# One dt-times-x product moved from GpSimd to VectorE, one gate moved by three slots, and one weighing moved from VectorE to GpSimd, in a selective-scan kernel on eight cores

## The diff under test

VectorE instead of GpSimd makes the second half of dt times x, after its work of slot 13, under a semaphore of its own. The gate of block 0 on VectorE goes from slot 15 to slot 18, and its item y0 on TensorE from slot 13 to slot 17; with that y0 stands behind dt0 and dt1 in the schedule, and the numbers of the items change: before xp, y0, dt0, dt1, dt2, dt3, r0, after xp, dt0, dt1, y0, dt2, dt3, r0. GpSimd weighs slot 30 as well, which VectorE weighed.

```diff
 SCHEDULE = {
...
-    "xp": (13, 15), "y0": (13, None), "dt0": (14, 16), "dt1": (14, 16), "dt2": (17, 18), "dt3": (19, 19),
+    "xp": (13, 15), "dt0": (14, 16), "dt1": (14, 16), "y0": (17, None), "dt2": (17, 18), "dt3": (19, 19),
     "r0": (20, 19), "out0": (20, 21), "t0": (21, 22), "t1": (23, 24), "y1": (24, None), "h22": (25, 25),
...
-GATE_AT = {8: 3, 15: 0, 22: 1, 30: 2}
-DTX_AT, LATE_DTX_AT, RESTART_AT = 31, 14, (31, 15)
+GATE_AT = {8: 3, 18: 0, 22: 1, 30: 2}
+DTX_AT, LATE_DTX_AT, RESTART_AT = 31, 13, (31, 15)
...
-POOL_AT = (2, 3, 6, 11, 14, 17, 20, 27)
+POOL_AT = (2, 3, 6, 11, 14, 17, 20, 27, 30)
...
 # ScalarE
                 def cut(t, h):
-                    act.wait_ge(dtx_ready, 2 * t + h + 1)
+                    act.wait_ge(late_dtx_ready if h else dtx_ready, t + 1)
...
 # VectorE
+                def make_late_dtx(t):
+                    dve.wait_ge(softplus_ready, t + 1)
+                    upto(dve, dbx_ready, SLOTS * t)
+                    nc.vector.tensor_tensor(pair(dtx, 1), pair(dt[t % 2], 1), pair(x[t % 2], 1), ALU.mult).then_inc(late_dtx_ready, 1)
...
                         if weigher(n) == "dve":
                             weigh(SLOTS * t + n)
+                        if n == LATE_DTX_AT:
+                            make_late_dtx(t)
...
 # GpSimd
-                def make_dtx(t, h):
+                def make_dtx(t):
                     pool.wait_ge(softplus_ready, t + 1)
-                    upto(pool, dbx_ready, SLOTS * (t - 1) + 16 * (h + 1))
-                    nc.gpsimd.tensor_tensor(pair(dtx, h), pair(dt[t % 2], h), pair(x[t % 2], h), ALU.mult).then_inc(dtx_ready, 1)
+                    upto(pool, dbx_ready, SLOTS * (t - 1) + 16)
+                    nc.gpsimd.tensor_tensor(pair(dtx, 0), pair(dt[t % 2], 0), pair(x[t % 2], 0), ALU.mult).then_inc(dtx_ready, 1)

                 def make_dbx(n):
                     t, j, g = n // SLOTS, n // GP % DB, n % GP
-                    if g == 0 and j % 2 == 0:
-                        pool.wait_ge(dtx_ready, 2 * t + j // 2 + 1)
+                    if g == 0 and j == 0:
+                        pool.wait_ge(dtx_ready, t + 1)
+                    if g == 0 and j == 2:
+                        pool.wait_ge(late_dtx_ready, t + 1)
...
-                        if n == LATE_DTX_AT:
-                            make_dtx(t, 1)
```

More of the change, by code:

```diff
@@ L412, in mambas @@
         b_loaded, c_loaded = ([sem(f"{n}_loaded{g}") for g in range(GP)] for n in "bc")
-        softplus_ready, dtx_ready, dt_cut = sem("softplus_ready"), sem("dtx_ready"), sem("dt_cut")
+        softplus_ready, dtx_ready, late_dtx_ready, dt_cut = sem("softplus_ready"), sem("dtx_ready"), sem("late_dtx_ready"), sem("dt_cut")
         decay_ready, dbx_ready = sem("decay_ready"), sem("dbx_ready")
@@ L1038, in _ @@
                     if first(t):
-                        make_dtx(t, 0)
+                        make_dtx(t)
                     for n in range(SLOTS):
@@ L1044, in _ @@
                             weigh(late)
-                        if n == LATE_DTX_AT:
-                            make_dtx(t, 1)
                         if not last(t) and n == DTX_AT:
-                            make_dtx(t + 1, 0)
+                            make_dtx(t + 1)
                     if last(t):
```

## The program it belongs to

```python
def _mamba(u, in_w, conv_w, conv_b, xp_w, dt_w, dt_b, A_log, Dp, out_w):
    x, z = jnp.split(u @ in_w.T, 2, axis=-1)              # D_INNER = 512 each
    ...
    x = jax.nn.silu(xc)                                   # xc: causal convolution of x, 4 taps
    xdbl = x @ xp_w.T                                     # dt rank 16, B 16, C 16
    dt = jax.nn.softplus(xdbl[..., :DT_RANK] @ dt_w.T + dt_b)
    dA = jnp.exp(dt[..., None] * A)
    dBx = (dt * x)[..., None] * Bm[:, :, None, :]
    # h = dA * h + dBx ;  y = sum over the 16 states of h * C
    y = ys + x * Dp
    y = y * jax.nn.silu(z)
    return y @ out_w.T
```

## The kernel as it stood

| | |
|---|---|
| median of 3 runs | 1405.13 us (1403.55 to 1449.05) |
| the profiled execution | 1406.75 us, span of its slowest core 1404.9 us (cores 1394.7 to 1404.9) |
| busy: PE, VectorE (DVE), ScalarE (ACT), GpSimd (POOL) | 78%, 81%, 73%, 81% of the span |
| chain that ended last, by engine | DVE 30%, ACT 27%, issue 14%, PE 13%, POOL 5% |
| VectorE's scans | 512 of 1773 ns, 904.9 us |
| VectorE's weighings | 304 of 690 ns, 209.7 us |
| VectorE idle before scans, released by ScalarE's decays | 91.5 us, of it 89.8 us before scans into hs (49 times, longest 4.0 us) |
| VectorE idle before scans, released by GpSimd's dbx | 40.2 us, once (the first scan) |
| GpSimd's dbx, weighings, dt times x | 512 of 1833 ns, 128 of 1240 ns, 32 of 1852 ns |

### Profiler output for the unedited kernel

How to read it: one execution, slowest core, us unless ns; L and a number is a source line. 1 busy time by engine, 2 the same in 40 slices (tenths; PEclk the granted TensorE clock), 3 DMA queues, 4 the chain that set the end, 5 groups by cost and what they waited for, 6 DMA issues and landing times.

```text
span 1404.9 us, 15403 instructions; the slowest of 8 cores (1394.7 to 1404.9 us)
## 1 busy us (share of the span) xinstructions
PE 1093.5 (78%) x4654; PEld 744.0 (53%) x4654; DVE 1134.0 (81%) x953; ACT 1021.8 (73%) x2050; POOL 1131.1 (81%) x681
## 2 busy tenths in 40 slices
PE   4877768788786878787787878788978888788565
PEld 3633445555555555565555555555646555555453
DVE  2410789898988889898889888998989898988993
ACT  0024686878778787878887788878788887887671
POOL 0001889898998989898989989898989899898990
PEclk9887889888898979898798989997999889897779
DMA  8242425060706043341506061443416070604202
GB/s 213 95 150 87 94 55 110 21 151 1 172 1 156 16 99 74 65 108 33 140 0 172 1 135 50 99 87 60 125 25 161 1 179 1 162 6 100 67 8 93
DMA packets 74514, 118.55 MB, mean 84 GB/s; under 512 B 7104, under 2 KB 55360, under 8 KB 74048
## 3 DMA queue, kind: packets, MB, share of 16 engines
q1 hardware_dynamic: 73344, 114.37, 33.4%
q10 hardware_dynamic: 1088, 3.21, 0.9%
HBM read 107.65 MB, written 9.90 MB: 84 GB/s over the span
## 4 chain that ended last, share of the span: by engine, by line
DVE 30%; ACT 27%; issue 14%; PE 13%; POOL 5%; DMA 2%; SPq 1%; DVEq 1%; ACTq 0%; POOLq 0%
DVE mamba_ps L954 21%; ACT mamba_ps L796 9%; DVE hs L954 7%; ACT hc L778 4%; POOL dbx L1023 4%; PE mamba_ps L569 3%; PE mamba_ps L577 2%; ACT hc L766 2%; DVE hc L961 2%; PE mamba_ps L702 2%; ACT x L839 2%; ACT L839 1%; ACT L847 1%; ACT L846 1%; PE mamba_ps L556 1%
## 5 line engine op out<-in xcount | busy, mean ns | idle before, releaser
L1023 POOL TENSOR_TENSOR dbx<-dtx,b_all 128x774 f32<-128x774 f32 x512 | 925.7, 1833 | 105.4 <-DVE hs L954 84.4
L954 DVE TENSOR_TENSOR_SCAN mamba_ps<-mamba_ps,dbx 128x779 f32<-128x779 f32 x384 | 678.0, 1773 | 45.2 <-POOL dbx L1023 40.2
L796 ACT ACTIVATE mamba_ps<-dt,w 128x392 f32<-128x392 f32 (+1 forms) x1024 | 559.8, 586 | 181.2 <-DVE hc L961 157.8
L702 PE MATMUL mamba_ps<-ident,hc 128*128 128x128 f32 x1728 | 272.9, 299 | 77.2 <-ACT ytr L859 56.0
L954 DVE TENSOR_TENSOR_SCAN hs<-mamba_ps,dbx 128x779 f32<-128x779 f32 x128 | 226.9, 1773 | 91.7 <-ACT mamba_ps L796 89.8
L702 PEld LDWEIGHTS mamba_ps<-ident,hc 128*128 128x128 f32 x1728 | 222.0, 154 | 142.0 <-ACT ytr L859 68.0
L961 DVE TENSOR_TENSOR hc<-mamba_ps,c_all 128x512 f32<-128x512 f32 x304 | 209.7, 690 | 41.1 <-DMA c_all<-bc_scratch 6.7
L569 PE MATMUL mamba_ps<-x,taps 128*128 128x392 f32 (+3 forms) x512 | 179.1, 493 | 6.8 <-ACT x L813 6.8
L1031 POOL TENSOR_TENSOR hc<-hs,c_all 128x512 f32<-128x512 f32 x128 | 158.7, 1240 | 1.0 <-DMA c_all<-bc_scratch 1.0
L569 PEld LDWEIGHTS mamba_ps<-x,taps 128*128 128x128 f32 x512 | 96.0, 195 | 65.8 <-ACT x L813 9.4
L556 PE MATMUL mamba_ps<-u,w 128*128 128x392 f32 x256 | 101.9, 534 | 34.9 <-ACT x L813 30.0
(11 more groups left out here) (94 smaller groups left out, 1077.7 us busy)
## 6 DMA issues: line engine op xcount, KB each, us to landing
b_all<-bc_scratch SPq DMA_DIRECT2D x128, 392.0 KB, 6.1
c_all<-bc_scratch SPq DMA_DIRECT2D x128, 256.0 KB, 8.8
utok<-u_image SPq DMA_DIRECT2D x16, 392.0 KB
y_scratch<-ytok SPq DMA_DIRECT2D x16, 256.0 KB, 2.3
w<-in_w SPq DMA_DIRECT2D x2, 1932.0 KB, 13.7
u_image<-uo SPq DMA_DIRECT2D x7, 448.0 KB, 2.7
xb<-in_x ACTq DMA_DIRECT2D x2, 896.0 KB, 23.7
part<-u_image SPq DMA_DIRECT2D x1, 1792.0 KB, 9.3
```

Source lines behind the costliest of these rows:

```text
L702: ins = nc.tensor.matmul(y_ps[:, c * 128:(c + 1) * 128], hc[n % HC_RING][:, e * NEEDED + c * 128:e * NEEDED + (c + 1) * 128], ident[:, :], ...
L796: ins = nc.scalar.activation(decay[g % 2][:, e * T:e * T + (T, LIVE)[e]], blk(dt[t % 2], j)[:, 0:(T, LIVE)[e]], ACT.Exp, scale=w[scan_of(t ...
L954: nc.vector.tensor_tensor_scan(dst, h, dbx[n % BX_RING][:, 0:T + LIVE], 0.0, ALU.mult, ALU.add).then_inc(scan_done, 1)
L1023: nc.gpsimd.tensor_tensor(view(dbx[n % BX_RING], 0, live), view(dtx, j * T, [[0, 2], [1, LIVE]]), view(b_all, 2 * g * T, live), ALU.mult). ...
```

## Timing with the edit

New time over old: 1.0128, so slower.

The changed kernel took 1424.51 us (median; before, beside it, 1406.93 us): 1.28% longer, ratio 1.0128 with a 95% interval of 1.009 to 1.0165. The forecast was 1404 us, 1393 to 1413.

A forecast was written before the change was run, and what follows sets the result against it. VectorE was taken to set the pace, except in three waits for ScalarE's decays. A free product, plus 10 us for the late gate and minus 10 us at slot 30 summed to about zero: 1404 us, 1393 to 1413 in 8 of 10 cases.

The forecast's parts named there:

- VectorE makes half of dt times x inside its wait for the decays of slot 14, free of cost: VectorE after slot 13: a product estimated at 0.97 us, ending near 719 inside a 3.50 us wait, costing nothing.
- The late gate holds r0's bank, and that costs 0.67 us a step: Ahead of softplus and slot 20: ScalarE takes the turned rows at about 732.18 instead of 731.51, 0.67 us later.
- what leaving slot 15 gives back: VectorE, slots 15 to 18: without the gate at slot 15 the weighings up to slot 18 come 0.32 us earlier.
- The sum for the stretch from slot 14 to slot 20, plus 10 us in 15 steps: Late gate holding r0's bank: 0.67 us in each of 15 steps, plus 10 us, in place of the 0.32 gain.
- GpSimd weighs slot 30, which saves 10 us: VectorE at slot 30, unbroken there: the slot shortens by 0.6 us, in 16 steps minus 10 us.
- the condition that the forecast had named for a slower outcome: Next step's slot 0: decays behind ScalarE's weighing of slot 28 hold the scan; slot 30's 10 us lost, 1415 us.

## Review

### Why the prediction was wrong

The main cause of the loss is the move of y0, the item that turns the output of block 0 back on TensorE, together with its gate on VectorE: with these two put back and the rest of the change kept, the kernel took 1399.7 us, against 1424.5 us for the changed kernel and 1406.8 us before. The move costs in two ways, which add up to 26.0 us in the stretch from slot 14 to slot 20 (15 steps, mean of eight cores).

The first is TensorE's clock. y0 had filled TensorE's wait for the rows that ScalarE copies for the dt items. Moved behind dt0 and dt1, it left TensorE idle there, for 0.74 us in most steps, a few us after a longer wait (2.7 to 2.85 us) behind which the granted clock had already been down. The clock then fell a second time in 97 of 120 steps, to a mean of 0.50 to 0.75 over the stretch from 5.5 to 9 us behind the scan of slot 14, and TensorE handed the dt items and the turned C rows (r0) late to ScalarE, whose softplus holds up the scan of slot 20. Three extra matmuls in that wait, whose results are thrown away, left the second fall in 3 of 120 steps and took the changed kernel from 1424.5 to 1409.1 us.

The second is a bank: y0's gate, now late, holds the bank that r0 needs. In a step at full clock that costs 0.93 us. Extra matmuls and a gate one slot earlier together gave 1397.2 us, below the 1406.8 us before.

The steps of the forecast, point by point:

- **VectorE makes half of dt times x inside its wait for the decays of slot 14, free of cost: right.** It was estimated at 0.97 us and took 0.97 us, inside the wait for the decays of slot 14, which fell from 3.50 to 2.63 us. With y0 and its gate put back, and the product and the ninth weighing kept, the kernel took 1399.7 us, a ratio of 0.9942 (0.9919 to 0.9965) to before.
- **The late gate holds r0's bank, and that costs 0.67 us a step: right in kind, too small.** In the steps at full clock the stretch from slot 14 to slot 20 went from 15.49 to 16.42 us, 0.93 us. Most of the difference is what leaving slot 15 gives back. I had put 0.32 us for it, from its start to the start of the next instruction; it is 0.08 us. Before, a slot with a gate takes 2.60 us (703.55 to 706.15) and the slot after it, without one, 2.52 us (706.15 to 708.67):

```profile
703.55 1.78 DVE L954 TENSOR_TENSOR_SCAN mamba_ps<-mamba_ps,dbx 128x779 f32<-128x779 f32 x1
705.24 0.41 DVE L941 TENSOR_TENSOR sz<-mamba_ps,sz 128x256 f32<-128x256 f32 x1
705.56 0.68 DVE L961 TENSOR_TENSOR hc<-mamba_ps,c_all 128x512 f32<-128x512 f32 x1
706.15 1.78 DVE L954 TENSOR_TENSOR_SCAN mamba_ps<-mamba_ps,dbx 128x779 f32<-128x779 f32 x1
708.07 0.69 DVE L961 TENSOR_TENSOR hc<-mamba_ps,c_all 128x512 f32<-128x512 f32 x1
708.67 1.78 DVE L954 TENSOR_TENSOR_SCAN mamba_ps<-mamba_ps,dbx 128x779 f32<-128x779 f32 x1
```

  The weighing needs the scan's result and starts 0.14 us after the scan's recorded end (707.93 to 708.07); the gate does not need it, begins 0.09 us before that end, and fills the pause.
- **The sum for the stretch from slot 14 to slot 20, plus 10 us in 15 steps: wrong, and this is the step that failed.** It measured plus 26.0 us (mean of eight cores). I had followed y0's bank and not its time on TensorE: which idle time it had filled, and what stood behind it in its new place. That term was put at nothing, without a reason. With the extra matmuls that keep the clock up, 12.7 us of the 26.0 remain (the bank); the other 13.3 us are the fallen clock. With the gate at slot 17 alone, which frees the bank earlier, the kernel still took 1426 us: where the clock is down, TensorE reaches r0 late by itself. In that profile six cores show a granted clock of 0.81 for 112 to 227 us; on the two without it the stretch still came to 11 and 13 us more than before. So neither half is the whole loss.
- **GpSimd weighs slot 30, which saves 10 us: half right.** Where the gain holds, the stretch from slot 27 to the next slot 0 goes from 10.99 to 10.39 us. In 48 of 120 steps it did not hold: the scan of slot 0 waited for its decays, for 0.96 us in most of them, and the stretch took 11.1 to 11.45 us. The decays stand behind ScalarE's own weighing of slot 28; this was the condition that the forecast had named for a slower outcome. In sum it gave 4.8 us. What made ScalarE late is TensorE's clock again: in all 48 steps that weighing waited 1.7 to 2.05 us for its item from TensorE (line 603), and the granted clock was 0.50 from 3 us ahead of the scan of slot 30 to 1 us behind it; in the other 72 it was 0.57 to 1.00 there. One such step of the changed kernel (core 1, timelines of ScalarE and VectorE):

```profile
455.14 1.14 ACT L778 ACTIVATE hc<-mamba_ps,c_turned 128x128 f32<-128x128 f32 x4 [2.05 <-PE mamba_ps L603]
...
457.30 1.79 DVE L954 TENSOR_TENSOR_SCAN mamba_ps<-mamba_ps,dbx 128x779 f32<-128x779 f32 x1 [0.96 <-ACT mamba_ps L796]
```

  No run changed the clock at that place alone, so here the link is read from the traces and not tested.

The Trainium skill (TensorE: Matmul & The Clock Gate, Part 1: The HAM clock gate) says that a gate passes either half of the pulses of a 2.4 GHz clock to TensorE or all of them, by how busy it has been. The rows agree with the two levels: in the kernel with the extra matmuls the granted clock was 0.51 in the 3.4 us behind TensorE's wait for silu, and 1.00 from there on, with TensorE busy for 2.43 of the next 2.50 us. The one other value on record is the 0.81 named above.

What stays open: why the fall costs so unequally in the steps of one kernel (16.4, 16.9, 17.8 or 20.3 us in that stretch). It goes with where the clock last came back to full. In the changed kernel it came back 0.4 to 2.5 us behind the start of the scan of slot 14 in 95 steps, and fell again in every one; in the 20 steps in which it was back by 0.2 us it stayed up. With the extra matmuls it came back in the same range in 68 steps and stayed up in all of them. No run moved that place alone.

### What to carry to other kernels

Before an item is moved on TensorE, look at what it fills where it stands: an item that seems off the path can be what keeps TensorE busy through a short wait, and here that kept its clock up. An item that holds a shared bank until another engine takes it has two ends to follow, the bank's next owner and what now queues behind it. To test whether a fallen clock costs the time, put matmuls whose result is overwritten into the idle stretch: here that made a kernel faster by 15 us.

### What the runs showed of the hardware

An idle stretch of mostly 0.74 us on TensorE, a few us after one of 2.7 to 2.85 us, went with a second fall of the granted clock from 2.4 to 1.2 GHz in 97 of 120 steps; with the same stretch filled by matmuls, in 3 of 120. In the steps shown the twelve summing matmuls took 2.49 us in the one case and 1.53 us in the other. On VectorE an independent operation of 0.41 us between a scan and the instruction that reads its result cost 0.08 us.
